# Seven rounded and seven exact sweeps of a gated recurrence: three kinds of semaphore waits left out on VectorE and TensorE

## What was changed

Three waits are left out where another one stands for them.

- The weighing no longer waits for the Z gate (`z_done`); it still waits for the candidate (`cand_done`), which ScalarE writes after that Z.
- The reset waited for the R gate (`r_done`) and for the scan of the same row one sweep earlier (`state_done`). It now waits for one of them: for `r_done`, whose product TensorE started after that scan, or, in sweep 2, for `state_done` alone.
- The seeding of the candidate's bank from the exact input waits for the low part (`cand_low`) only while the seeding item is below `FULL_ITEM`, which holds for the first seed of each of the two chunks.

```diff
                 pe.wait_ge(cand_done, item + 1)
                 if full:
-                    pe.wait_ge(cand_low, chunk_of(item) + 1)
+                    if item < FULL_ITEM:
+                        pe.wait_ge(cand_low, chunk_of(item) + 1)
                     seed_exact_cand(chunk_of(item))
...
             def weigh_of(item):
-                dve.wait_ge(z_done, item + 1)
                 dve.wait_ge(cand_done, item + 1)
                 weigh_cand(item % B).then_inc(update_done, 1)
 
             def reset_of_item(item):
-                dve.wait_ge(r_done, r_swept(item))
-                dve.wait_ge(state_done, item - B + 1)
+                if keeps_reset(item):
+                    dve.wait_ge(state_done, item - B + 1)
+                else:
+                    dve.wait_ge(r_done, r_swept(item))
                 reset_state(item % B, state_before(item), r_of(item), reset_of(item)).then_inc(reset_done, 1)
```

## The computation

```python
Z = sigmoid(xz + H @ Whz.T + bhz)
R = sigmoid(xr + H @ Whr.T + bhr)
H_tilda = tanh(xh + (R * H) @ Whh.T + bhh)
H_new = Z * H + (1.0 - Z) * H_tilda
Y = H_new @ Whq.T + bhq
```

## Baseline

| | before |
|---|---|
| median of 3 runs (lowest to highest) | 74.23 us (73.78 to 74.95) |
| profiled execution: its own time, its span | 73.97 us, 72.2 us |
| busy in the span: PE, DVE, ACT, POOL | 66.0, 56.7, 52.6, 9.6 us |
| 12 to 30 us (rounded sweeps): PE, DVE, ACT busy of 18 us | 17.35, 17.82, 17.64 us |
| 30 to 54 us (mostly exact sweeps): PE, DVE, ACT busy of 24 us | 23.84, 22.20, 21.72 us |
| 54 to 72 us (experts, store): PE, DVE, ACT busy of 18 us | 14.97, 10.73, 5.79 us |
| granted TensorE clock in all three stretches | 1.00 |

### Profiler output for the unedited kernel

The page is one execution under the profiler, slowest core; times in us unless marked ns, Lnnn a source line. Parts: engine busy times, 40 slices in busy tenths (PEclk is TensorE's granted clock), DMA queues, the critical chain, the costliest instruction groups (busy, mean ns, idle before and its releaser), DMA issues.

```text
span 72.2 us, 1852 instructions; the slowest of 8 cores (71.3 to 72.2 us)
## 1 busy us (share of the span) xinstructions
PE 66.0 (91%) x552; PEld 55.2 (77%) x552; DVE 56.7 (79%) x236; ACT 52.6 (73%) x221; POOL 9.6 (13%) x20
## 2 busy tenths in 40 slices
PE   5958999999999999999999999999999999999920
PEld 5954477887777667799999999999968988577800
DVE  0024989999999999999899999999973699988220
ACT  0728599999999999999999999999522892530000
POOL 6329402000000000000000000000009930000000
PEclk9999999999999999999999999999999999999999
DMA  0673850000000000000000000000000000000022
GB/s 0 145 240 60 313 198 1 0 9 0 0 0 9 0 0 0 0 0 5 0 9 0 0 5 0 0 0 0 9 0 5 0 0 0 0 0 0 0 87 68
DMA packets 1198, 2.10 MB, mean 29 GB/s; under 512 B 268, under 2 KB 1060, under 8 KB 1188
## 3 DMA queue, kind: packets, MB, share of 16 engines
q1 hardware_dynamic: 900, 1.74, 8.0%
q10 hardware_dynamic: 288, 0.24, 1.0%
HBM read 1.71 MB, written 0.26 MB: 27 GB/s over the span
## 4 chain that ended last, share of the span: by engine, by line
PE 59%; DVE 20%; issue 7%; DMA 6%; ACT 4%; DVEq 0%
PE bank L321 37%; PE bank L481 10%; DVE state_round L748 7%; DVE reset_round L740 6%; DMA w_in_sb<-w_in 6%; DVE update L744 5%; PE bank L533 5%; PE bank L527 3%; PE bank L520 1%; PE bank L492 1%; ACT r_round L618 1%; ACT z_gate L608 1%; DVE x L753 1%; ACT cand L624 1%; PE bank L382 1%
## 5 line engine op out<-in xcount | busy, mean ns | idle before, releaser
L744 DVE SCALAR_TENSOR_TENSOR update<-z_gate,cand 128x128 f32<-128x128 f32 x60 | 16.6, 279 | 1.6 <-ACT cand L612 1.0
L624 ACT ACTIVATE cand<-bank 128x128 f32<-128x128 f32 x56 | 15.8, 282 | 1.1 <-PE bank L321 0.8
L321 PE MATMUL bank<-state_full,w_rec_sb 128*128 128x128 f32 x96 | 16.1, 290 | 0.0
L621 ACT ACTIVATE z_gate<-bank 128x128 f32<-128x128 f32 x56 | 15.9, 284 | 0.0
L748 DVE TENSOR_TENSOR_SCAN state_round<-z_gate,update 128x129 f16<-128x129 f32 x32 | 13.5, 426 | 0.0
L321 PE MATMUL bank<-state_round,w_rec_round 128*128 128x128 f16 x60 | 12.5, 221 | 0.7 <-DVE state_round L748 0.2
L321 PEld LDWEIGHTS bank<-state_full,w_rec_sb 128*128 128x128 f32 x96 | 12.5, 190 | 0.5
L321 PE MATMUL bank<-x_round,w_in_round 128*128 128x256 f16 x44 | 11.4, 274 | 0.8 <-ACT w_in_round L604 0.8
L321 PE MATMUL bank<-ones_round,bias_diagonal 128*128 128x256 f16 x44 | 11.4, 272 | 0.3 <-POOL bias_diagonal L966 0.3
L321 PE MATMUL bank<-reset_full,w_rec_sb 128*128 128x128 f32 x56 | 11.3, 284 | 0.0
L748 DVE TENSOR_TENSOR_SCAN state_full<-z_gate,update 128x129 f32<-128x129 f32 x24 | 10.1, 420 | 0.0
(11 more groups left out here) (97 smaller groups left out, 102.0 us busy)
## 6 DMA issues: line engine op xcount, KB each, us to landing
moe_w<-w_moe SPq DMA_DIRECT2D x1, 968.0 KB
x_sb<-x_t SPq DMA_DIRECT2D x2, 128.0 KB, 3.9
out_t<-out_sb SPq DMA_DIRECT2D x2, 128.0 KB, 2.9
w_in_sb<-w_in ACTq DMA_DIRECT2D x1, 195.0 KB, 4.1
w_rec_sb<-w_rec SPq DMA_DIRECT2D x1, 192.0 KB, 4.1
small_sb<-small ACTq DMA_DIRECT2D x1, 34.5 KB, 4.2
sel_sb<-selectors SPq DMA_DIRECT2D x1, 24.0 KB
```

The costliest lines, as they stand in the source:

```text
L321: return pe.matmul(dst, lhs, rhs, start=start, stop=stop, skip_group_check=True)
L621: return act.activation(z_gate[:, b:b + count, 1:SLOT], by_row(bank_of(Z, b, count)), ACT.Sigmoid)
L624: return act.activation(row_tokens(cand, b, count), bank_of(H, b, count), ACT.Tanh)
L744: return dve.scalar_tensor_tensor(out=update[:, b:b + count, 1:SLOT], in0=z_gate[:, b:b + count, 1:SLOT], scalar=1.0, in1=by_row(row_token ...
```

## Expected

The prediction took VectorE to set the pace in the rounded sweeps and TensorE and ScalarE in the exact ones. 14 x 0.03 = 0.4 us off the rounded items, nothing elsewhere: 74.2 - 0.4 = 73.8 us, between 72.8 and 74.5.

## Measured

Faster: a run takes 0.82% less time than it did.

| | before | after |
|---|---|---|
| median of 22 runs (lowest to highest) | 74.21 us (73.72 to 75.64) | 73.53 us (73.20 to 74.81) |
| ratio, 95% interval | | 0.9918 (0.9897 to 0.9939) |
| profiled execution: its own time, its span | 73.97, 72.2 us | 73.61, 71.9 us |
| instructions of the profiled core | 1852 | 1724 |
| busy: PE, DVE, ACT, POOL | 66.0, 56.7, 52.6, 9.6 us | 66.0, 55.9, 52.4, 9.3 us |

The kernel is 0.8% faster (0.6 to 1.0% by the interval). Each ratio leaves out the executions in which some cores fell into a second, slower state, so it need not be the quotient of the medians, which are over all. 128 instructions are gone: 60 weighings, 56 resets and 12 seedings have one less each.

What follows compares the result with a forecast made beforehand.

Steps and rivals of the forecast that it cites:

- The failed step: Rounded sweeps, reset behind a weighing that waited: a wait shows with about 0.03 us, 14 x 0.03 = 0.4 us gained.
- The exact sweeps and the seeding: Exact sweeps: TensorE and ScalarE hold the pace, nothing counted; the seeding's wait is hidden as well.
- the low tail of the forecast: VectorE: each of 116 or so waits left out worth 0.03 us, 3 us less; faster by over 2%: chance 0.15.
- The strongest way to the other side: Exact sweeps: reset alone with `r_done` starts 0.07 us later; 14 items, 74.2 + 1.0 = 75.2 us; no own chance.

## Afterwards

### Why the prediction was right in size and wrong in its reason

The main cause of the gain: the candidate's wait, the one that is met last, now sits in the weighing itself, and a weighing that has to wait is let go 0.03 us after its candidate instead of 0.10. With no wait left out, only with the weighing's two waits written in the other order, the kernel took 73.48 us beside 74.01 (ratio 0.9911, 0.9876 to 0.9945), as much as the change wins (0.9918, 0.9897 to 0.9939). With the change made but the weighing's wait put back it took 74.90 us, more than before the change: the release was back at 0.10 us, and two single late instructions of VectorE added some 0.6 us. (The weighing is VectorE's (Z - 1) * candidate, which waits for the candidate that ScalarE writes; the reset is its R * state. An item is one batch row in one sweep over the 128 steps: items 4 to 31 are seven rounded sweeps, from item 32 on the sweeps are exact, and each item ends with a scan on VectorE.)

- **The size.** Forecast were 73.8 us and a gain of 0.4 us; measured were 73.53 us and 0.68 us between the medians, inside the range of 72.8 to 74.5. From the first scan to the last, where the trace can follow it, the gain is 0.42 us.
- **The failed step.** The forecast held that waits met long before cost only the stepping over them, and that this shows in a reset 0.21 instead of 0.18 us behind a weighing that had waited, 14 times 0.03 us. That distance did not change: a core has 10 resets at 0.21 us after the change, and had 11 before (not 14), though no wait instruction stands between the two any more. It does not come from a wait. What cost time was that the wait met first held the place in the instruction, so that the open one stood ahead of it. The near hit in the sum is luck, a coincidence of two terms of the same size.
- **The term in its place.** 0.07 us for each weighing that waits and whose delay reaches the end. A core had about 20 waiting ones before. Six of them gave something in the rounded sweeps, together near 0.4 us, with 0.07 us given back at items 33 to 35. The others gave nothing: in the exact sweeps the reset behind the weighing waits for R anyway, 0.46 us behind it instead of 0.40.
- **What was missing in the sum.** Another 0.15 us came from one late instruction, number 188 of VectorE's stream, that fell in the recurrence before and behind it after, as the stream got shorter. Three more instructions ahead of the recurrence of the kernel before took those 0.15 us away at that place and brought 0.30 us at another, near number 60. With only the weighing's two waits in the other order, number 188 stayed where it was and 0.05 of the 0.15 us were left; so the earlier release hides most of this loss too.
- **The exact sweeps and the seeding.** That they gain nothing steady was right: items 40 to 59 take 17.40 us before and after. The reason, that TensorE and ScalarE hold the pace and VectorE has room, was only half right. VectorE's weighing has room, its reset has none: with the changed kernel's reset let go by R 0.07 us later (its two waits kept, in the other order), every second item there took 1.06 or 1.07 us instead of 1.00 or 1.03. That kernel took 75.18 us, of which two single late instructions are some 0.5 us.
- **The reset's and the seeding's waits** gave nothing in the ordinary items, and the low tail of the forecast, 0.03 us for each of 116 waits or 3 us in all, did not come. With only the weighing's wait left out every item takes what it takes after the whole change, but for item 13, which is 0.20 us longer by a late instruction, number 60, that the changed kernel does not show. The time of the slowest core can't tell that kernel from the kernel before (0.9993, 0.9949 to 1.0036); the mean span of its cores can, with 71.47 us against 71.75 before and 71.22 after the change. So the earlier release alone gives about half of the gain in that program, and all of it in the one with the turned order (71.23 us), where no such instruction costs more than 0.05 us.
- **The strongest way to the other side** was a reset let go by R 0.07 us later once its second wait was gone. It stayed at 0.03 us, since `r_done` had been the wait carried by the reset all along. The pair of numbers on which this rival rested, 0.10 us for the weighing and 0.03 for the reset, was the whole mechanism; it was read there as a danger to the reset, and not as 0.07 us to be won at the weighing.

What stays open: the median of the slowest core fell by 0.68 us, while the mean span of a core fell by 0.53 us and the distance between the first and the last scan by 0.42 us; where the rest comes from is not shown. The kernel with the weighing's wait put back looks the same way: 1.4% slower than before by the slowest core of a few executions, 0.44 us or 0.6% by the mean span of its cores, 0.41 us by its scans. And why numbers 60 and 188 cost time in some programs and not in others was not tried. Number 60 does not show in the kernel before, after the change and with the turned order; number 188 does not show with the weighing's wait alone left out, nor in the kernel before with three more instructions ahead, though it falls in the recurrence in both.

### What to carry to other kernels

Where an instruction waits for two semaphores, look in the trace how long after the last releaser's end it starts, and compare it with another instruction that waits: 0.10 against 0.03 us here was a wait standing in an instruction of its own, and writing the wait that is met last first in the program gave the same as leaving the other out, 0.9 and 0.8%, within their intervals. Which wait an instruction carries has to be read from the compiled program or the trace; here it was the one written first. It pays only where that instruction's start reaches the end; behind it another wait can take it back. Before believing a difference of a few tenths of a microsecond between two versions, follow the same items through both traces: a single late instruction that moves with the length of the stream can be as large as the effect. And compare the spans of all cores, not only the slowest one's: they told apart two kernels here that the time of the slowest core did not.

### What the runs showed of the hardware

- A VectorE instruction that carries the open wait starts 0.03 to 0.04 us after the releaser's end; one whose open wait stands in an instruction ahead starts after 0.10 to 0.11 us. This held for the weighing and for the reset, each in both arrangements. The Trainium skill, in "Perfetto Trace Analysis", section "DVE / Act Engine Instruction (TENSOR_ADD, Activation, etc)", has an instruction decoded and pushed into a wait queue first and its semaphores waited for there. The runs are in line with it: with the open wait in the instruction itself 0.03 us are left once the semaphore comes, and with the open wait ahead of it some 0.07 us more follow. That these 0.07 us are the instruction's decoding is an inference.
- In seven of the eight programs VectorE was late by 0.05 to 0.44 us at or next to instruction 60 or 188 of its stream, 128 apart, with all that they needed at hand, on all 8 cores alike. In the changed kernel neither showed. The Trainium skill, in "Runtime: NRT & Kernel Launch", section "Instruction fetch mechanics", says that the instruction memory is refilled in blocks of 256 instructions and that crossing one is mostly hidden. Here the distance was 128, the packets of one instruction queue were of some 8 KB (0.04 MB in 5; those of the other were of some 16 KB, 0.08 MB in 5), and at these places up to 0.44 us were not hidden; the measurement decides. That the late places are such crossings is inferred.
